# Attention of a token tower: values as stationary column tiles, P streaming, denominators of four batches in one piece

## The chip, the cores and the metric

The kernel runs on one core of a Trainium2 chip. The metric is the time of one execution on the device in microseconds (us); lower is better. Its engines are TensorE (PE in the rows; PEld is its weight load), VectorE (DVE), ScalarE (ACT), GpSimd (POOL) and the DMA queues, here those of SyncE (SP).

## What is computed

Three layers on 32 sequences ("batches") of 128 tokens, everything in float32:

```python
h = grad_of_soft_needleman_wunsch(theta, A)          # theta from embedded tokens, (32,128,128)
h = h + attention(layernorm(h))                      # below
h = h + moe(layernorm(h))                            # 8 experts, 2 per token, 128 -> 512 -> 128

def attention(x):                                    # x: (32, 128, 128), 8 heads of 16
    xh = layernorm(x).reshape(B, T, H, d)
    Q = einsum('bthd,hd->bht', xh, Wq); K = einsum('bthd,hd->bht', xh, Wk)   # one number per head and token
    V = einsum('bthd,hde->bhte', xh, Wv)
    P = softmax(-(Q[:, :, :, None] - K[:, :, None, :]) ** 2 / d ** 0.5, axis=-1)
    O = einsum('bhts,bhse->bhte', P, V)
    return O.transpose(0, 2, 1, 3).reshape(B, T, E) @ Wm + x
```

The change touches the attention alone: P V, the division by the softmax's denominators, and the way to the product with Wm. Wv and Wm are multiplied into one matrix beforehand, so that the "values" in the kernel are the normalised inputs themselves.

## The kernel before

The program has three stages: the alignment gradient (up to about 225 us), the attention with the routing to the experts (about 230 to 507 us, its last parts later), and 71 tiles of 128 rows for the experts.

The attention works on one batch per step, `n` in `STEPS_OF_ATTENTION` (-18 to 60). Every engine has its own list of pieces, written out by hand and executed in order; `pair(piece, n, ahead)` puts the piece for batch `n + ahead` in step `n`, `quad(piece, n, ahead)` a piece for four batches, where `n + ahead` is a multiple of four. `wait_ge` on a semaphore stops an engine with all that stands behind it; `need` is the same where the number is above zero.

TensorE in step `n`: `distances(n+2)` (differences of queries and keys of 8 heads, 128x1024, in PSUM banks 3 and 4, L614); `turn_and_attend(n)`: for each head a transpose of the exponentials of batch n (P, `sq`) into banks 5 and 6 (L634) and, with the turned P of batch n-1 (`pt`) as the stationary operand, the product with the head's 16 values and a column of ones (`va`, 17 columns) into bank 7 (L639), so that the denominator comes out beside the 16 numerators; then, in one step of four each, `turn_tokens` (L593), `gate_logits` (L677), `turn_heads` (four transposes of the normalised heads, L651), `ranks` (L685), `project` (queries and keys, four products on 32 output partitions each, L602), `turn_inputs` (L669), `merge` (product with Wm, L660).

VectorE in step `n`, in this order: `read_ranks`, `nearest(n+2)` (smallest distance of each row, L1323), `queries_keys` (L1313 to L1317), `residual` (adds the attention, L1346, then moments L1264 to L1269), `posterior` (L1257 to L1259), `first_moments`, `turned` (copy of half of the turned P for odd n, L1332), `second_norms` (L1284 to L1287, L1355), `first_norms` (L1284 to L1307), `normalise(n-1)` (reciprocal of the 8 denominators, L1339, multiply, L1340), `choose` (the two experts, L1361 to L1374), `places` (L1384 to L1398), `log_posterior` (L1248), `weights_low` (L1404, the first 16 steps), and in step 29 `early_tiles` (L1420 to L1433).

ScalarE in step `n`: `heads_high` (L923), `tokens_high`, `inputs`, `exponentials(n+1)` (8 heads, L910), `posterior`, `root_first`, `qk_high`, `values` (fills `va`, L892), `square(n+2)` (L903), `turned` (L916, for even n L918 too), `root_second`, `copy_inputs`, `gates`, `weights_high`.

GpSimd sends the routed rows (indirect DMA, L1041) and, before attention, sets constants. The first expert tile begins when attention is through (`experts_begin`, then `up`, L550); from step 33 on the tiles run between the last pieces of the routing.

Of the kernel before, what the change touches and what calls it, by code (L numbers as in the profile page):

```python
# [5 lines left out]
def tower(nc, tok_x, tok_y, we_t, w_proj, b_proj, w_gap, b_gap, iota66, wqk_pl, wv_bd, w_m, w_g, w_up, v_up, w_down,  # L6
# [27 lines left out]
    with ctx:  # L34
# [41 lines left out]
        nvt = sb("nvt", [128, NB])  # L76
        zdiag = sb("zdiag", [128, NB])
# [88 lines left out]
        on = [sb(f"on{k}", [T, 4, T]) for k in range(2)]  # L166
        ont = sb("ont", [128, 512])
# [10 lines left out]
        va = [sb(f"va{k}", [128, 4, NH, HD + 1]) for k in range(2)]  # L178
# [8 lines left out]
        rc = sb("rc", [128, 2, NH])  # L187
# [19 lines left out]
        yrow = [on[k // 4][:, k % 4, :] for k in range(4)]  # L207
# [79 lines left out]
        s_o = sem("s_o")  # L287
        s_on = sem("s_on")
        s_ontp = sem("s_ontp")
        s_ont = sem("s_ont")  # L290
# [256 lines left out]
        def _(pe):  # L547
# [70 lines left out]
            def turn_and_attend(n):  # L618
# [8 lines left out]
                if n > 0:  # L627
                    need(pe, s_pta, pta(n))
                    need(pe, s_ptd, ptd(n))
                    pe.wait_ge(s_va, q + 1)  # L630
                    need(pe, s_on, turned)
                for h in range(NH):
                    if n < NB:
                        last = nc.tensor.transpose(ps[:, 5 + h // 4, T * (h % 4):T * (h % 4) + T],  # L634
                                                   sq[n % 3][:, T * h:T * h + T], eye_sb[:])
                        if h == NH - 1:
                            last.then_inc(s_ptp, 1)
                    if n > 0:
                        m = nc.tensor.matmul(ps[:, 7, (HD + 1) * h:(HD + 1) * (h + 1)],  # L639
                                             pt[turned % 2][:, T * h:T * h + T], va[q % 2][:, k, h, :],  # L640
                                             start=True, stop=True)
                        if h == NH - 1:
                            m.then_inc(s_o, 1)

            def turn_heads(q):

                pe.wait_ge(s_on, 4 * q + 4)
                pe.wait_ge(s_xnt, min(q + 4, NQ))
                need(pe, s_x3t, q - 1)
                for k in range(4):  # L650
                    m = nc.tensor.transpose(ps[:, 0, T * k:T * k + T], on[q % 2][:, k, :], eye_sb[:])  # L651
                m.then_inc(s_ontp, 1)

            def merge(q):

                pe.wait_ge(s_ont, q + 1)
                need(pe, s_h1, q)
                for k in range(4):
                    c = slice(T * k, T * k + T)
                    m = nc.tensor.matmul(ps[:, 1, c], ont[:, c], wm_sb[:], start=True, stop=True)  # L660
                m.then_inc(s_rp, 1)

            def turn_inputs(q):

                pe.wait_ge(s_x3, q + 1)
                pe.wait_ge(s_ont, min(q + 2, NQ))
# [14 lines left out]
            def ranks(q):  # L681

                pe.wait_ge(s_msk, q + 1)
                pe.wait_ge(s_ont, min(q + 3, NQ))
# [899 lines left out]
```

## Time and profile before

| | us |
|---|---|
| median of 3 runs | 795.18 (794.44 to 795.98) |
| the profiled execution, its own time | 793.92 |
| its span, first to last instruction | 792.1 |
| TensorE matmul busy | 455.0 |
| VectorE busy | 529.8 |
| ScalarE busy | 384.6 |
| mean granted TensorE clock | 0.821 |

The busy times are shares of a span with three quite different stages, so none of them says by itself what sets the time.
### The profile page before, as it was taken

The page shows a single profiled execution, that of the slowest core. Times are in us where ns is not written, and L with a number is a line of the kernel's source. Part 1 is how long each engine was busy: PE and PEld are TensorE (multiplying, and loading weights), DVE is VectorE, ACT ScalarE, POOL GpSimd, SP SyncE. Part 2 cuts the span into 40 slices and gives each one's busy share as a digit, 9 for nine tenths or more (in the row PEclk, how much of TensorE's full clock was granted, in tenths as well). Part 3 has the DMA queues.
Part 4 walks back from the last instruction along what each step waited for, and adds up shares of the span by engine and source line. Part 5 has one row for each costly group of instructions (what it writes and reads, how often), then busy time and mean ns, then how long its engine had stood idle before and what let it go on. Part 6 is the DMA issues. An engine that isn't in the chain of part 4 may idle for free. (4 is left out here: it accounts for less than half of the span.)

```text
span 792.1 us, 12584 instructions
## 1 busy us (share of the span) xinstructions
PE 455.0 (57%) x2539; PEld 388.1 (49%) x2540; DVE 529.8 (67%) x1944; ACT 384.6 (49%) x1105; POOL 227.6 (29%) x416
## 2 busy tenths in 40 slices
PE   1300000000002589889799996868579999999960
PEld 0200000000001478678677885756457888888850
DVE  2789999999938866978977675546444444444425
ACT  1344544454401868677575674435324545445420
POOL 1054545454400000000403403343362333333330
PEclk9999999999999855555555555597689999999995
DMA  4387330403163222134200000111112111111119
GB/s 92 80 183 171 76 67 21 87 1 86 26 164 104 69 74 87 55 92 117 72 5 27 26 7 28 42 42 38 35 54 66 48 43 43 46 41 45 44 35 292
DMA packets 112835, 53.98 MB, mean 68 GB/s; under 512 B 56732, under 2 KB 108572, under 8 KB 112691
## 3 DMA queue, kind: packets, MB, share of 16 engines
q1 hardware_dynamic: 106222, 44.53, 22.8%
q0 software_dynamic: 4320, 8.47, 3.3%
q10 hardware_dynamic: 2237, 0.38, 0.3%
q8 instruction: 18, 0.29, 0.2%
q14 instruction: 38, 0.31, 0.1%
HBM read 29.61 MB, written 24.19 MB: 68 GB/s over the span
## 5 line engine op out<-in xcount | busy, mean ns | idle before, releaser
L1041 POOL DMA_INDIRECT xd_dram<-pay,slot x64 | 64.3, 1005 | 264.9 <-DVE pay L1398 247.8
L639 PEld LDWEIGHTS ps<-va,pt 128*128 128x128 f32 x512 | 128.6, 330 | 0.0
L634 PE MATMUL ps<-eye_sb,sq 128*128 128x128 f32 x256 | 109.7, 436 | 21.4 <-DVE on L1340 20.5
L1062 POOL DMA_INDIRECT y_dram<-on,dest x71 | 69.8, 983 | 143.0 <-DVE on L1479 103.1
L639 PE MATMUL ps<-va,pt 128*128 128x17 f32 x512 | 108.4, 294 | 0.0
L586 PE MATMUL ps<-zdiag,ones_f 32*128 32x32 f32 x2 | 0.6, 406 | 181.3 <-DVE zdiag L1228 181.3
L634 PEld LDWEIGHTS ps<-eye_sb,sq 128*128 128x128 f32 x256 | 83.5, 327 | 41.0 <-issue 35.6
L1457 DVE TENSOR_TENSOR sq<-sq,ps 128x512 f32<-128x512 f32 x71 | 48.8, 688 | 80.4 <-PE ps L552 51.6
L1025 POOL TENSOR_TENSOR D<-D 128x128 f32<-128x128 f32 x130 | 56.3, 433 | 119.4 <-DVE D L1174 59.9
L586 PEld LDWEIGHTS ps<-zdiag,ones_f 32*128 32x128 f32 x2 | 0.5, 308 | 181.4 <-DVE zdiag L1228 181.4
L954 ACT ACTIVATE sq<-ps 128x512 f32<-128x512 f32 x71 | 42.4, 598 | 93.5 <-PE ps L552 76.9
L725 PE MATMUL ps<-wdn,xnt 128*128 x568 | 79.5, 285 | 9.5 <-issue 5.4
L725 PEld LDWEIGHTS ps<-wdn,xnt 128*128 128x128 f32 x568 | 72.0, 199 | 13.2 <-issue 13.2
L910 ACT ACTIVATE sq<-sq,mn 128x128 f32<-128x128 f32 x256 | 77.9, 395 | 0.0
L831 ACT ACTIVATE D<-D 64x2 f32<-64x2 f32 (+1 forms) x154 | 31.3, 204 | 94.6 <-DVE D L1160 78.5
L1479 DVE TENSOR_SCALAR on<-ps,rowgate 128x128 f32<-128x128 f32 x71 | 24.9, 350 | 49.5 <-PE ps L725 31.1
L960 ACT ACTIVATE xnt<-ps 128x512 f32<-128x512 f32 x71 | 42.4, 597 | 18.8 <-remote 8.3
L1185 DVE TENSOR_TENSOR_SCAN D<-ps,D 128x64 f32<-128x64 f32 x130 | 45.5, 350 | 4.7
L1160 DVE TENSOR_TENSOR_SCAN D<-ps,D 128x64 f32<-128x64 f32 x130 | 44.1, 340 | 5.3 <-DMA D<-th_dram 4.5
L715 PE MATMUL ps<-eye_sb,sq 128*128 128x128 f32 x284 | 44.9, 283 | 4.6 <-issue 4.6
L903 ACT ACTIVATE sq<-ps 128x1024 f32<-128x1024 f32 x32 | 32.6, 1020 | 27.9 <-DVE mn L1325 21.2
L614 PE MATMUL ps<-kx,qs 32*128 32x512 f32 x64 | 37.2, 677 | 13.7 <-ACT sq L903 9.9
(218 smaller groups left out, 1154.5 us busy)
## 6 DMA issues: line engine op xcount, KB each, us to landing
stage<-xd_dram SPq DMA_DIRECT2D x71, 65.0 KB
D<-th_dram SPq DMA_DIRECT2D x16, 208.0 KB, 3.8
g_dram<-D SPq DMA_DIRECT2D x14, 208.0 KB, 4.2
x_dram<-D SPq DMA_DIRECT2D x14, 208.0 KB, 4.3
h0q<-g_dram SPq DMA_DIRECT2D x8, 256.0 KB, 3.0
gb<-g_dram SPq DMA_DIRECT2D x8, 256.0 KB, 3.4
xf<-x_dram SPq DMA_DIRECT2D x8, 256.0 KB, 3.1
xb<-x_dram SPq DMA_DIRECT2D x8, 256.0 KB, 3.7
```

The costliest lines, as they stand in the source:

```text
L634: last = nc.tensor.transpose(ps[:, 5 + h // 4, T * (h % 4):T * (h % 4) + T], sq[n % 3][:, T * h:T * h + T], eye_sb[:])
L639: m = nc.tensor.matmul(ps[:, 7, (HD + 1) * h:(HD + 1) * (h + 1)], pt[turned % 2][:, T * h:T * h + T], va[q % 2][:, k, h, :], start=True, s ...
L715: m = nc.tensor.transpose(ps[:, 5, T * n:T * n + T], hid[c % 2][:, T * n:T * n + T], eye_sb[:])
L725: m = nc.tensor.matmul(ps[:, 7, 0:E], hidt[c % 2][:, T * n:T * n + T], wdn[:, bass.ds(e, 1), n, :].rearrange("p e n -> p (e n)"), start=(n ...
L910: m = nc.scalar.activation(v, v, ACT.Exp, bias=mn[:, n % 3, h:h + 1], scale=-1.0 / HD ** 0.5)
L954: nc.scalar.activation(act_up[c % 2], ps[:, 3, :], ACT.Silu).then_inc(s_silu, 1)
L1025: pool.tensor_tensor(C3[:, k, 0:2, :], shifted(M, at, 1, 2), bass.AP(tensor=n.tensor, offset=n.offset, ap=[n.ap[0], [H, 1], [0, 2], [1, H] ...
L1041: pool.indirect_dma_start(xd_dram, bass.IndirectOffsetOnAxis(slot[:, q, j, k:k + 1], 0), pay[q % 2][:, k, j, :], None).then_inc(s_sc[2 * k ...
L1062: pool.indirect_dma_start(y_dram, bass.IndirectOffsetOnAxis(dest[:, c:c + 1], 0), yrow[c], None, bounds_check=2 * NB * T - 1, oob_is_err=F ...
L1160: nc.vector.tensor_tensor_scan(row(M, at), above(k), TH[:, s, :], cells(M, at, 0, 1), ALU.max, ALU.subtract).then_inc(s_row, 1)
L1185: nc.vector.tensor_tensor_scan(row(X, at), weights_of(i * ROWS + k)[:, 2, :], V[:, k % 2, :], cells(X, at, 0, 1), ALU.mult, ALU.add).then_ ...
L1457: V_.tensor_tensor(hid[c % 2], act_up[c % 2], ps[:, 4, :], ALU.mult).then_inc(s_hid, 1)
```

## The change

The values become the stationary operand, 32 columns wide: two heads share a column tile of TensorE, the even one in the first 16 columns, the odd one in the last 16, with zeros in the rest (`va` has 32 columns per head). The turned P streams (128 moving columns), so the numerators come out transposed: 128 partitions of heads and values, 128 tokens. The denominators come from a second set of eight products with constant stationaries (`spread_sb`), which add the denominators of four batches and eight heads into one piece of 128x128. The eight turns of batch n come first, all products of batch n-1 behind them. After four batches ScalarE copies numerators and denominators to SBUF (`numerators`), VectorE takes one reciprocal of 128x128 (`denominators`), TensorE spreads it over the 16 values of each head with constant masks (`spread`, four products), VectorE multiplies 128x512 (`normalise`), and `merge` takes that directly. `turn_heads`, `heads_high` and the reciprocal and multiply of every batch go. `merge` stands one step later, `residual` and `second_norms` on VectorE and `root_second` on ScalarE one step earlier or later as the diff shows. GpSimd sets the new constants.

```diff
-        on = [sb(f"on{k}", [T, 4, T]) for k in range(2)]
-        ont = sb("ont", [128, 512])
+        rden = sb("rden", [128, T])
+        heads_sb = sb("heads_sb", [128, 4, T])
+        ybuf = sb("ybuf", [T, 4, T])
+        ont = [sb(f"ont{k}", [128, 5 * T]) for k in range(2)]
...
-        va = [sb(f"va{k}", [128, 4, NH, HD + 1]) for k in range(2)]
+        va = [sb(f"va{k}", [128, 4, NH, 2 * HD]) for k in range(2)]
...
                     pe.wait_ge(s_va, q + 1)
-                    need(pe, s_on, turned)
-                for h in range(NH):
-                    if n < NB:
+                    if k == 0:
+                        need(pe, s_num, 2 * q)
+                    if k == 3:
+                        need(pe, s_h1, q)
+                if n < NB:
+                    for h in range(NH):
                         last = nc.tensor.transpose(ps[:, 5 + h // 4, T * (h % 4):T * (h % 4) + T],
                                                    sq[n % 3][:, T * h:T * h + T], eye_sb[:])
-                        if h == NH - 1:
-                            last.then_inc(s_ptp, 1)
-                    if n > 0:
-                        m = nc.tensor.matmul(ps[:, 7, (HD + 1) * h:(HD + 1) * (h + 1)],
-                                             pt[turned % 2][:, T * h:T * h + T], va[q % 2][:, k, h, :],
-                                             start=True, stop=True)
-                        if h == NH - 1:
-                            m.then_inc(s_o, 1)
-
-            def turn_heads(q):
-
-                pe.wait_ge(s_on, 4 * q + 4)
-                pe.wait_ge(s_xnt, min(q + 4, NQ))
-                need(pe, s_x3t, q - 1)
+                    last.then_inc(s_ptp, 1)
+                if n > 0:
+                    for h in [*range(0, NH, 2), *range(1, NH, 2)]:
+                        bank, at = (1, 0) if k == 3 else (7, T + T * k)
+                        nc.tensor.matmul(ps[16 * (h - h % 2):16 * (h - h % 2) + 32, bank, at:at + T],
+                                         va[q % 2][:, k, h, :], pt[turned % 2][:, T * h:T * h + T],
+                                         start=(k in (0, 3) and h % 2 == 0), stop=(k == 3 and h % 2 == 1))
+                    for h in [*range(0, NH, 2), *range(1, NH, 2)]:
+                        m = nc.tensor.matmul(ps[16 * (h - h % 2):16 * (h - h % 2) + 32, 7, 0:T],
+                                             spread_sb[:, 2 * k + h % 2, :], pt[turned % 2][:, T * h:T * h + T],
+                                             start=False, stop=(k == 3 and h % 2 == 1))
+                    m.then_inc(s_o, 1)
+
+            def spread(q):
+
+                pe.wait_ge(s_rden, q + 1)
+                pe.wait_ge(s_num, 2 * q + 2)
                 for k in range(4):
-                    m = nc.tensor.transpose(ps[:, 0, T * k:T * k + T], on[q % 2][:, k, :], eye_sb[:])
-                m.then_inc(s_ontp, 1)
+                    m = nc.tensor.matmul(ps[:, 1, T * k:T * k + T], heads_sb[:, k, :], rden[:], start=True, stop=True)
+                m.then_inc(s_bc, 1)
 
             def merge(q):
 
-                pe.wait_ge(s_ont, q + 1)
-                need(pe, s_h1, q)
+                pe.wait_ge(s_on, q + 1)
...
-                pe.wait_ge(s_on, NB)
+                pe.wait_ge(s_num, 2 * NQ)
...
-                quad(turn_heads, n, -5)
+                quad(spread, n, -5)
                 quad(ranks, n, -14)
                 quad(project, n, 6)
                 quad(turn_inputs, n, -11)
-                quad(merge, n, -7)
+                quad(merge, n, -6)
...
-            def heads_high(q):
-                act.wait_ge(s_ontp, q + 1)
-                need(act, s_rp, q)
-                nc.scalar.activation(ont[:], ps[:, 0, :], ACT.Copy).then_inc(s_ont, 1)
+            def numerators(q):
+                act.wait_ge(s_o, 4 * q + 4)
+                need(act, s_rp, q - 1)
+                nc.scalar.activation(ont[q % 2][:, 0:4 * T], ps[:, 7, :], ACT.Copy).then_inc(s_num, 1)
+                nc.scalar.activation(ont[q % 2][:, 4 * T:5 * T], ps[:, 1, 0:T], ACT.Copy).then_inc(s_num, 1)
...
-                quad(heads_high, n, -6)
...
-                quad(root_second, n, -9)
+                quad(numerators, n, -4)
+                quad(root_second, n, -8)
...
+            pool.memset(spread_sb[:], 0.0)
             pool.memset(ones_f[:], 1.0).then_inc(s_init, 1)
             pool.wait_ge(s_init, 1)
+            for j in range(8):
+                pool.memset(spread_sb[:, j, j::8], 1.0)
...
-                pool.memset(va[r][:, :, :, HD:HD + 1], 1.0).then_inc(s_consts, 1)
+                pool.memset(va[r][:], 0.0).then_inc(s_consts, 1)
+            pool.wait_ge(s_const, 16 * 10)
+            for k in range(4):
+                eye = eye_sb[:, 2 * k:2 * k + 1]
+                of_heads = bass.AP(tensor=eye.tensor, offset=eye.offset, ap=[eye.ap[0], [32, 4], [1, 2], [0, HD]])
+                m = pool.tensor_copy(heads_sb[:, k, :].rearrange("p (c j d) -> p c j d", j=2, d=HD), of_heads)
+            m.then_inc(s_consts, 1)
...
-            def normalise(n):
-                q, k = n // 4, n % 4
-                dve.wait_ge(s_o, n + 1)
-                need(dve, s_ontp, q - 1)
-                o = ps[:, 7, 0:NH * (HD + 1)].rearrange("p (h d) -> p h d", d=HD + 1)
-                link(V_.reciprocal(rc[:, 1, :], o[:, :, HD]))
-                V_.tensor_tensor(on[q % 2][:, k, :].rearrange("p (h d) -> p h d", d=HD), o[:, :, 0:HD],
-                                 over(rc[:, 1, :], HD), ALU.mult).then_inc(s_on, 1)
+            def denominators(q):
+                dve.wait_ge(s_num, 2 * q + 1)
+                need(dve, s_bc, q)
+                V_.reciprocal(rden[:], ont[q % 2][:, 0:T]).then_inc(s_rden, 1)
+
+            def normalise(q):
+                dve.wait_ge(s_bc, q + 1)
+                V_.tensor_tensor(ont[q % 2][:, T:5 * T], ont[q % 2][:, T:5 * T], ps[:, 1, :], ALU.mult).then_inc(s_on, 1)
...
                 pair(nearest, n, 2)
+                quad(normalise, n, -5)
                 quad(queries_keys, n, 4)
-                quad(residual, n, -8)
+                quad(residual, n, -7)
                 quad(posterior, n, 11)
                 quad(first_moments, n, 11)
                 pair(turned, n, 0)
-                quad(second_norms, n, -10)
+                quad(second_norms, n, -9)
                 quad(first_norms, n, 9)
-                pair(normalise, n, -1)
+                quad(denominators, n, -4)
                 quad(choose, n, -13)
```

## Rows read from the trace of the kernel before

**Rows 1.** Table by windows: busy us of each engine, clock, DMA share, GB/s.
```profile
269.20:297.65 28.45, 23.24 (x117) 19.97 (x117) 21.68 (x57) 21.55 (x55) 0.00 (x0) 0.52 0.24 72
297.65:325.84 28.19, 26.53 (x129) 22.54 (x128) 20.95 (x56) 21.18 (x55) 0.00 (x0) 0.50 0.27 79
325.84:357.19 31.35, 27.29 (x142) 23.41 (x141) 26.09 (x83) 24.45 (x65) 0.00 (x0) 0.55 0.24 71
357.19:390.57 33.38, 27.41 (x143) 23.51 (x142) 29.29 (x105) 22.09 (x59) 5.19 (x4) 0.55 0.39 103
390.57:421.65 31.08, 29.27 (x144) 25.12 (x143) 25.90 (x98) 19.83 (x54) 8.01 (x9) 0.50 0.06 18
421.65:450.15 28.50, 26.19 (x140) 22.52 (x139) 19.10 (x72) 19.57 (x53) 8.07 (x9) 0.56 0.06 20
450.15:476.17 26.02, 24.75 (x132) 21.70 (x131) 17.13 (x70) 17.02 (x43) 6.15 (x8) 0.57 0.05 16
476.17:507.66 31.49, 21.88 (x122) 20.32 (x122) 17.40 (x84) 10.61 (x31) 8.38 (x9) 0.55 0.10 29
```

**Rows 2.** Timeline of TensorE in step 13.
```profile
357.19 1.22 PE L614 MATMUL ps<-kx,qs 32*128 32x512 f32 x2
...
362.62 1.09 PE L651 MATMUL ps<-eye_sb,on 128*128 128x128 f32 x4
```

**Rows 3.** Timeline of VectorE in the quad of steps 13 to 16.
```profile
359.79 0.69 DVE L1257 TENSOR_TENSOR xf<-xf,h0q 128x512 f32<-128x512 f32 x1
...
364.23 0.20 DVE L1339 RECIPROCAL rc<-ps 128x8 f32<-128x8 f32 x1
...
364.67 0.18 DVE L1369 COPY lg<-ps 128x32 f32<-128x32 f32 x1
...
367.52 0.68 DVE L1404 TENSOR_TENSOR vup_lo<-stage,vup_hi 128x512 fp32r<-128x512 f32 x1
...
369.46 0.16 DVE L1284 TENSOR_TENSOR nwt<-r 128x4 f32<-128x4 f32 x1
...
371.29 0.20 DVE L1339 RECIPROCAL rc<-ps 128x8 f32<-128x8 f32 x1
...
376.18 0.69 DVE L1332 COPY pt<-ps 128x512 f32<-128x512 f32 x1 [2.30 <-PE ps L634]
...
388.62 0.68 DVE L1346 TENSOR_TENSOR thf<-thf,ps 128x512 f32<-128x512 f32 x1
...
390.73 0.21 DVE L1339 RECIPROCAL rc<-ps 128x8 f32<-128x8 f32 x1
```

**Rows 4.** Timeline of TensorE in step 16.
```profile
388.80 1.84 PE L677 MATMUL ps<-wg_sb,x3t 128*128 128x8 f32 x8 [4.01 <-issue]
```

**Rows 5.** Timeline of TensorE at the projection in step 2.
```profile
281.51 0.66 PE L602 MATMUL ps<-xnt,wqk_sb 128*32 128x128 f32 x8
282.10 1.22 PE L614 MATMUL ps<-kx,qs 32*128 32x512 f32 x2
```

**Rows 6.** Timeline of TensorE in steps 11 and 12.
```profile
345.44 1.09 PE L669 MATMUL ps<-eye_sb,pay 128*128 128x128 f32 x4
346.33 1.91 PE L660 MATMUL ps<-wm_sb,ont 128*128 128x128 f32 x8
348.18 1.00 PE L614 MATMUL ps<-kx,qs 32*128 32x512 f32 x2
```

**Rows 7.** Timeline of TensorE: turns of batch 0, without products between them.
```profile
264.33 1.97 PE L634 MATMUL ps<-eye_sb,sq 128*128 128x128 f32 x8
```

**Rows 8.** Page, costliest groups: busy us, mean ns of one, idle before.
```profile
L903 ACT ACTIVATE sq<-ps 128x1024 f32<-128x1024 f32 x32 | 32.6, 1020 | 27.9 <-DVE mn L1325 21.2
```

**Rows 9.** Timeline of VectorE in step 3.
```profile
287.49 0.69 DVE L1332 COPY pt<-ps 128x512 f32<-128x512 f32 x1 [2.71 <-PE ps L634]
```

**Rows 10.** Timeline in steps 29 and 31.
```profile
485.01 0.60 ACT L916 ACTIVATE pt<-ps 128x512 f32<-128x512 f32 x1 [4.74 <-remote]
...
495.59 0.45 PE L634 MATMUL ps<-eye_sb,sq 128*128 128x128 f32 x1 [4.82 <-DVE on L1340]
```

More of the change, by code:

```diff
@@ L76, in tower @@
         nvt = sb("nvt", [128, NB])
+        spread_sb = sb("spread_sb", [128, 8, 2 * HD])
         zdiag = sb("zdiag", [128, NB])
@@ L186, in tower @@
         mn = sb("mn", [128, 3, NH])
-        rc = sb("rc", [128, 2, NH])
+        rc = sb("rc", [128, NH])
         lg = sb("lg", [128, 4, NX])
@@ L206, in tower @@
         xrow = [stage[k // 2][:, ROW * (k % 2):ROW * (k % 2) + ROW] for k in range(4)]
-        yrow = [on[k // 4][:, k % 4, :] for k in range(4)]
+        yrow = [ybuf[:, k, :] for k in range(4)]
         xcol_hi = [sb(f"xcol_hi{k}", [128, T], fr)[:, :] for k in range(2)]
@@ L287, in tower @@
         s_o = sem("s_o")
+        s_num = sem("s_num")
+        s_rden = sem("s_rden")
+        s_bc = sem("s_bc")
         s_on = sem("s_on")
-        s_ontp = sem("s_ontp")
-        s_ont = sem("s_ont")
         s_rp = sem("s_rp")
@@ L657, in merge @@
-                need(pe, s_h1, q)
+                pe.wait_ge(s_on, q + 1)
                 for k in range(4):
                     c = slice(T * k, T * k + T)
-                    m = nc.tensor.matmul(ps[:, 1, c], ont[:, c], wm_sb[:], start=True, stop=True)
+                    m = nc.tensor.matmul(ps[:, 1, c], ont[q % 2][:, T + T * k:2 * T + T * k], wm_sb[:], start=True, stop=True)
                 m.then_inc(s_rp, 1)
@@ L665, in turn_inputs @@
                 pe.wait_ge(s_x3, q + 1)
-                pe.wait_ge(s_ont, min(q + 2, NQ))
                 need(pe, s_rkc, q)
@@ L683, in ranks @@
                 pe.wait_ge(s_msk, q + 1)
-                pe.wait_ge(s_ont, min(q + 3, NQ))
+                pe.wait_ge(s_xnt, min(q + 6, NQ))
                 nc.tensor.matmul(ps[:, 0, 0:32], below_sb[:], msk[:, :, :].rearrange("p b e -> p (b e)"),
@@ L765, in _ @@
             pe.wait_ge(s_const, 16 * 10)
-            pe.wait_ge(s_consts, 5)
+            pe.wait_ge(s_consts, 6)
             pe.wait_ge(s_wraw, 1)
@@ L891, in values @@
                 act.wait_ge(s_xn, q + 1)
-                nc.scalar.activation(va[q % 2][:, :, :, 0:HD], xn[q % 2][:].rearrange("p b (h d) -> p b h d", d=HD),
+                act.wait_ge(s_consts, 5)
+                v = va[q % 2][:]
+                nc.scalar.activation(bass.AP(tensor=v.tensor, offset=v.offset,
+                                             ap=[v.ap[0], [4 * HD, 2 * NH], [3 * HD, 2], [1, HD]]),
+                                     xn[q % 2][:].rearrange("p b (c j d) -> p (b c) j d", j=2, d=HD),
                                      ACT.Copy).then_inc(s_va, 1)
@@ L1322, in nearest @@
                 need(dve, s_p, n - 2)
-                link(V_.tensor_reduce(rc[:, 0, :], ps[:, 3:5, :].rearrange("p a (h s) -> p (a h) s", s=T),
+                link(V_.tensor_reduce(rc[:], ps[:, 3:5, :].rearrange("p a (h s) -> p (a h) s", s=T),
                                       AX.X, ALU.min, apply_absolute_value=True))
-                V_.scalar_tensor_tensor(mn[:, n % 3, :], rc[:, 0, :], 1.0 / HD ** 0.5, rc[:, 0, :],
+                V_.scalar_tensor_tensor(mn[:, n % 3, :], rc[:], 1.0 / HD ** 0.5, rc[:],
                                         ALU.mult, ALU.mult).then_inc(s_mn, 1)
```

## The prediction

> **What bounds the kernel now.** I first read the table by windows, cut where every fourth block of distances starts: eight stretches that I call quads [rows 1]. They are the attention stage. In quads 5 and 21 TensorE (the PE column) is busy for over nine tenths of the stretch, in quads 13 and 17 VectorE for 29.3 of 33.4 and 25.9 of 31.1 us; the granted clock is 0.50 to 0.57, so nearly all of it runs at the lower level, 1.2 GHz. (A quad is named by its first step: 1, 5, 9, ..., 29. Quad 29 reaches to the first expert tile.) What follows is a chain in the order of the program, so an earlier end of attention moves the rest forward by as much.
>
> Next the timeline of TensorE in a step: the turns and the old attend products run from the end of the distances, 358.4, to 362.62, about 4.2 us [rows 2]. Of the six instructions of a head three load 128 columns; the products, 17 columns wide, are short. Then VectorE's timeline of quad 13 [rows 3]: from 357.19 on it stands still only for 2.30 us before the copy at 376.18, and TensorE waits 4.01 us for it at the gate logits [rows 4]. So quads 13 and 17 hang on VectorE's order; 5, 21 and 25 mostly on TensorE; 1 and 29 on waits in both.
>
> **The change part by part.**
>
> *Attend products.* Eight products (stationary P, moving 17 columns) become sixteen with 32-column stationaries and 128 moving columns, on four column tiles, behind the eight turns instead of among them. The queries-and-keys projection has just that shape: four such products, two passes each, took 0.66 us [rows 5]; the merge's eight passes over the full array, 128 moving columns too, took 1.91 [rows 6], 0.22 apart and a tail of 0.15 to 0.2. So 0.66 is two waves of 0.22 and a tail: the four tiles do run side by side. Sixteen are eight waves: 1.76 us. Eight turns in a row: 1.97 us with their tail, some 1.75 without [rows 7]. New block 3.5 instead of 4.2 us: 0.75 saved per step at this clock. Besides, the turned copies may start 2.0 us after the block begins, not 4.2. Bounds for the sixteen: 0.9 us (all at 2.4 GHz) and 2.6 us (64 instructions at the projection's own 16 in 0.66 us, if that were a limit of issue). I take 1.76, the nearest row.
>
> The rule that speaks against it: the Trainium skill, TensorEngine Tiling (Array Packing), Key Properties, says that a change of tiling mode drains TensorE. The trace does not show such a cost: the distances began at 282.10, before the projection's last pass had ended at 282.17 [rows 5]. By the rule two changes a step would each lay open a tail of at most 0.22 us, and the sum below would be about 3 us worse; I go by the row.
>
> *Spread instead of turned heads.* Four transposes (1.09 us [rows 2]) become four full products; the merge has their shape, 1.91 [rows 6]: +0.8 us per quad on TensorE.
>
> *VectorE's arithmetic.* Four times reciprocal and multiply, 0.44 us each (364.23 to 364.67 [rows 3]), go: 1.76. In come a product over 128x512, as the copy of that size 0.69, and a reciprocal over 128x128, between 0.20 (that of 8 columns) and 3.2 (sixteen times that); it stands after the queries and keys, where VectorE next waits for TensorE anyway. I take 0.8. Gain about 0.3, within the error.
>
> *ScalarE.* One 0.6 us copy becomes one of that size and a smaller one, behind the last attend of a quad; the first turns of the next quad wait for both. About 0.9 us, mostly under the gate logits. I take 0.7 in quad 5 and nothing elsewhere; a gain is excluded, since work is only added; the upper end is 0.9 in each quad.
>
> *GpSimd's memsets and head masks* stand before attention and in the first microseconds, where that engine is idle; I cost them at nothing (price if not covered: below 5 us, once).
>
> *What moves on VectorE.* This decides. In the first step of a quad the new normalise stands directly behind the nearest-key reduction and waits for the spread, which TensorE does after distances, turns and attends of that step. Behind it in VectorE's queue stand posterior, moments, the odd turned copy (for which TensorE's next turns wait), now also second_norms, and choose. Time S of the spread's end after the quad's start: distances 1.1, turns 1.75, attends 1.76, spread 1.9, tail 0.24: 6.75 us at the low clock. But that is dense streaming, and the row of dense work shows what it does: transposes from 345.44, merge from 346.33, then distances in 1.00 us [rows 6] instead of 1.22 [rows 2]: the clock went to the high level in the midst of them, some 3.3 us after the dense run began. So at 3.3 us the sixteen are a third done, the rest takes 0.6 us and the spread 1.0: S is about 5.2. At the high level throughout, with all of these halved but the hops, it would be some 3.9.
>
> **The sum, quad by quad.** *Quads 13 and 17* [rows 3]: the reduction ends 2.6 us after the start, so VectorE waits S - 2.6 = 2.6; normalise +0.7; old normalise -0.44; second_norms (369.46 to 371.29) +1.83 ahead of choose: 4.7 later at the end of choose. From there to the copy at 376.18 it took 8.66. Now: weights 0.6 and reduction 1.33 (367.52 to 369.46), the square 1.02 [rows 8], distances 1.22, the next reduction 1.33 and hops, 3.7 in all, residual 2.1 (388.62 to 390.73; it has moved ahead of that copy): 7.75, so -0.9. One more old normalise -0.44. Net +3.3 each, +6.6.
>
> *Quads 5 and 9*: the odd copy of the first step comes 3.3 us later; the two steps after it have 0.75 less on TensorE each and copies that start sooner, but the residual 2.1 ahead of the next odd copy: +0.7 each, +1.4.
>
> *Quads 21 and 25*: no posterior behind normalise. TensorE saves 4 x 0.75 - 0.8 = 2.2 at most; VectorE's longer path (the wait, and second_norms ahead of choose) eats some of it, I take 0.5 and 0.8: -1.7 and -1.4.
>
> *Quad 1*: no normalise yet. The odd copy at 287.49 waited 2.71 us for the turns [rows 9]; with turns first that wait goes and the chain behind it (first norms, next reduction, square) comes forward; with three blocks shorter by 0.75: -2.7 - 2.3 = -5.0.
>
> *Quad 29*: TensorE's last turns waited 4.82 us at 495.59 for a normalise that stood behind choose and the early table [rows 10]; that wait is gone. I give back 0.7 for the numerators' copies and the reciprocal, which now stand between the last attend and the first expert tile. -4.1. (The copy at 485.01 waited 4.74 us for something the profile doesn't name [rows 10]; I leave it in.)
>
> Sum: 6.6 + 1.4 - 3.1 - 5.0 - 4.1 = -4.2 us. Against the profiled execution's 793.92 (span 792.1 and 1.8 around it) that is 789.7; the median of the runs shown is 795.18, 1.3 above it, so for a median of runs 790.9, 0.5% faster. Six quads hang on S, and quad 29 partly: one microsecond of S is about 6.5 us of time.
>
> **The rivals.** *The clock stays low.* One mechanism: VectorE, stopped in normalise until the spread. With S = 6.75 it costs 1.55 x 6.5 = 10 us more: +6, 801. It decides for slower from S = 5.9 on. For it: the granted clock was 0.50 in most of attention [rows 1], quads 13 and 17 begin with TensorE just out of a wait of 4 us [rows 4], and issue-bound attends would do the same. Against: the dense row of before [rows 6].
>
> *The clock rises for good.* TensorE has no 17-column products any more, and the granted clock goes to 0.8 or more. S = 3.9: -8.5 us; the two quads that TensorE leads get another 1.5 each: -16, 779. Against: three dense microseconds lifted the clock once [rows 6], and the quad around them still has a mean of 0.55 [rows 1].
>
> *The change does nothing on balance*: VectorE's order sets the middle quads, and what 1 and 29 gain is what 13 and 17 lose (with S near 5.8): 794 to 796.
>
> *The tiles don't run side by side*: 32 passes of 0.22 make 7 us per step, 3.5 more on TensorE than now: +100 us. The projection's row [rows 5] excludes nearly all of it.
>
> **How the numbers follow.** A measurement tells this kernel from no change at about 0.2%, 1.6 us. Sum as worked out (786 to 793): 0.45. Clock up for good (774 to 785): 0.17. No change on balance: 0.15. Clock low or issue-bound (797 to 806): 0.21. Serial tiles: 0.02. Faster: 0.45 x 0.9 + 0.17 = 0.57; slower 0.24; same 0.19. The range leaves out the serial tiles and half of each outer case: 779 to 803; the likeliest case's own is 786 to 793.
>
> **What would show it.** Right: quads 13 and 17 some 3 us longer, quad 1 and the tail shorter; VectorE idle 2 to 3 us before normalise, released by the spread; turns of one step in a row, attends in 1.0 to 1.8 us, granted clock between 0.6 and 0.8 in attention. Wrong: attends above 2.5 us; normalise that doesn't wait; quads 21 and 25 that don't shrink (then a copy or ScalarE led them); first turns of a quad waiting for ScalarE's numerators; second_norms waiting for the sends of an earlier quad, which end near it in the short quads.

## The result, and the profile after

The changed kernel takes 810.85 us (median of 8 runs, 807.88 to 812.8) against 795.29 us for the kernel before (8 runs): a ratio of 1.0192, 95% interval 1.0172 to 1.0213. It is 15.6 us slower, where 790.9 had been forecast, and outside the range. The profiled execution has a span of 808.6 us, 16.5 longer than before's 792.1.

The table by windows of the changed kernel, cut again at the distances of steps 1, 5, 9, ..., 29 and ending with the first expert tile (columns as in [rows 1]):

```profile
269.04:290.97 21.93, 14.82 (x180) 10.57 (x181) 19.03 (x49) 20.26 (x53) 0.00 (x0) 0.84 0.28 83
290.97:321.62 30.65, 20.43 (x197) 15.15 (x197) 22.62 (x61) 21.18 (x55) 0.00 (x0) 0.72 0.24 70
321.62:355.25 33.63, 22.79 (x208) 17.30 (x209) 26.80 (x71) 25.24 (x67) 0.00 (x0) 0.70 0.25 76
355.25:392.00 36.75, 21.49 (x212) 16.19 (x211) 28.76 (x98) 22.21 (x60) 5.22 (x4) 0.78 0.35 94
392.00:427.35 35.35, 20.39 (x211) 15.33 (x211) 25.84 (x91) 19.75 (x55) 7.70 (x9) 0.79 0.05 16
427.35:456.16 28.81, 22.25 (x207) 16.64 (x206) 18.84 (x65) 19.35 (x54) 7.51 (x9) 0.74 0.06 19
456.16:482.54 26.38, 18.81 (x199) 14.07 (x199) 15.80 (x60) 16.24 (x43) 5.63 (x7) 0.82 0.05 17
482.54:510.46 27.92, 20.09 (x194) 16.03 (x194) 17.23 (x75) 13.52 (x36) 7.53 (x9) 0.68 0.10 28
```

Against [rows 1], quad by quad, with the forecast in brackets: -6.5 (-5.0), +2.5 (+0.7), +2.3 (+0.7), +3.4 (+3.3), +4.3 (+3.3), +0.3 (-1.7), +0.4 (-1.4), -3.6 (-4.1). The sum is +3.0 where -4.2 was forecast. TensorE is less busy than before in every quad, by 1.8 to 8.9 us, and the time still grew: what is lost stands in waits.

But attention explains only 3 of 16.5 us. The first expert tile starts 2.8 us later than before, the second 13.3 us: the two are 15.7 us apart, where they were 5.2 apart before (507.66 and 512.81). VectorE's timeline of the changed kernel at these tiles shows why:

```profile
510.84 0.69 DVE L1363 TENSOR_TENSOR ont<-ont,ps 128x512 f32<-128x512 f32 x1 [1.71 <-PE ps L661]
...
520.37 1.12 DVE L1377 TENSOR_SCALAR pay<-thf,mv,r 128x128 f32<-128x128 f32 x4 [8.10 <-issue]
521.40 0.19 DVE L1391 COPY lg<-ps 128x32 f32<-128x32 f32 x1
...
524.09 0.19 DVE L1395 TENSOR_TENSOR msk<-ohk 128x32 bf16<-128x32 f32 x1
...
524.27 0.68 DVE L1479 TENSOR_TENSOR sq<-sq,ps 128x512 f32<-128x512 f32 x1
```

L1377 is `second_norms` of batch quad 6 (batch quad q is the batches 4q to 4q+3; a quad without that word is a stretch, named by its first step). It overwrites the `pay` buffer that the rows of batch quad 4 are sent from. GpSimd's timeline has the first and the last of those eight sends:

```profile
508.94 0.96 POOL L1063 DMA_INDIRECT xd_dram<-pay,slot  x1 [18.26 <-DVE pay L1420]
...
517.80 0.96 POOL L1063 DMA_INDIRECT xd_dram<-pay,slot  x1 [0.30 <-DMA xd_dram<-pay,slot]
```

So VectorE stands still until the last send has landed, and `choose` of batch quad 5 (L1391 to L1396) and tile 0's product (L1479) are queued behind it. TensorE waits for the mask at the ranks, with the merge and tile 1 behind:

```profile
510.46 0.77 PE L554 MATMUL ps<-wup_hi,xcol_hi 128*128 x1
...
524.34 0.21 PE L693 MATMUL ps<-msk,below_sb 128*128 128x32 bf16 x1 [11.04 <-DVE msk L1395]
...
526.12 0.77 PE L554 MATMUL ps<-wup_hi,xcol_hi 128*128 x1
```

In the kernel before the same wait existed, a step later, with tile 1's product and the next ranks behind it but not `choose`; the forecast has no row of it. VectorE's timeline there:

```profile
507.33 0.18 DVE L1369 COPY lg<-ps 128x32 f32<-128x32 f32 x1
...
515.77 1.12 DVE L1355 TENSOR_SCALAR pay<-thf,mv,r 128x128 f32<-128x128 f32 x4 [3.41 <-issue]
```

There `choose` of batch quad 5 began at 507.33, ahead of the wait. `second_norms` of batch quad 7 waits too in the changed kernel (6.96 us, the start at 548.49), and not before: there the tiles fall another 2.2 us back. The rest of the 3 us behind the second tile comes near the twentieth, where the run with the second norms a step later loses time as well; its cause was not looked for.

The forecast's own quad 13, TensorE and then VectorE after the change (answers to [rows 2, 3, 6]):

```profile
355.25 1.22 PE L618 MATMUL ps<-kx,qs 32*128 32x512 f32 x2
356.40 1.97 PE L641 MATMUL ps<-eye_sb,sq 128*128 128x128 f32 x8
358.30 1.07 PE L647 MATMUL ps<-pt,va 128*32 128x128 f32 x16
359.15 0.66 PE L651 MATMUL ps<-pt,spread_sb 128*32 128x128 f32 x16
359.74 1.16 PE L661 MATMUL ps<-rden,heads_sb 128*128 128x128 f32 x8
360.83 0.73 PE L618 MATMUL ps<-kx,qs 32*128 32x512 f32 x2
366.31 1.94 PE L641 MATMUL ps<-eye_sb,sq 128*128 128x128 f32 x8 [4.76 <-DVE pt L1354]
```

```profile
360.94 0.69 DVE L1363 TENSOR_TENSOR ont<-ont,ps 128x512 f32<-128x512 f32 x1 [3.00 <-PE ps L661]
...
365.37 0.69 DVE L1354 COPY pt<-ps 128x512 f32<-128x512 f32 x1
...
366.76 1.11 DVE L1377 TENSOR_SCALAR pay<-thf,mv,r 128x128 f32<-128x128 f32 x4
```

The reader is to see the mechanism that the forecast described: normalise (L1363) is released by the spread (L661), and posterior, moments and the odd copy (365.37) come after it, so that TensorE's next turns wait 4.76 us for that copy. The attends (L647, L651) go from 1.07 to 0.66 us: the clock rises in their midst. In quad 5 it did not rise in time:

```profile
290.97 1.19 PE L618 MATMUL ps<-kx,qs 32*128 32x512 f32 x2 [3.18 <-ACT sq L915]
292.66 1.94 PE L641 MATMUL ps<-eye_sb,sq 128*128 128x128 f32 x8 [0.49 <-ACT ont L936]
294.52 1.08 PE L647 MATMUL ps<-pt,va 128*32 128x128 f32 x16
295.38 1.08 PE L651 MATMUL ps<-pt,spread_sb 128*32 128x128 f32 x16
296.39 1.82 PE L661 MATMUL ps<-rden,heads_sb 128*128 128x128 f32 x8
298.13 0.73 PE L618 MATMUL ps<-kx,qs 32*128 32x512 f32 x2
```

Here everything up to the spread runs at the low level, the clock rises within the spread, and the next distances run at the high level. Normalise starts 7.3 us after the quad's start in quads 5 and 9, 5.7 in 13, 6.6 in 17, 7.2 in 21, 8.0 in 25 and 10.0 in 29.

### The profile page after: what moved, and what is told of

Same layout as the page of the kernel before. It is cut to its first block and busy times, and to the rows that moved or that the text cites. A ratio compares the mean times of both kernels' runs of the same rounds, so it can differ in the third digit from the quotient of the medians.

```text
span 808.6 us, 13621 instructions
## 1 busy us (share of the span) xinstructions
PE 410.0 (51%) x3083; PEld 330.7 (41%) x3084; DVE 527.6 (65%) x1896; ACT 384.6 (48%) x1113; POOL 230.2 (28%) x429
## 5 line engine op out<-in xcount | busy, mean ns | idle before, releaser
L1084 POOL DMA_INDIRECT y_dram<-ybuf,dest x71 | 69.9, 984 | 144.8 <-DVE ybuf L1501 108.2
L1479 DVE TENSOR_TENSOR sq<-sq,ps 128x512 f32<-128x512 f32 x71 | 48.8, 687 | 87.0 <-PE ps L556 57.0
L641 PE MATMUL ps<-eye_sb,sq 128*128 128x128 f32 x256 | 49.8, 359 | 32.5 <-DVE pt L1354 28.5
L641 PEld LDWEIGHTS ps<-eye_sb,sq 128*128 128x128 f32 x256 | 39.8, 185 | 47.7 <-issue 47.7
L1345 DVE TENSOR_REDUCE rc<-ps 128x8 f32<-128x1024 f32 x32 | 39.0, 1218 | 24.0 <-PE ps L618 24.0
L1501 DVE TENSOR_SCALAR ybuf<-ps,rowgate 128x128 f32<-128x128 f32 x71 | 24.9, 350 | 43.5 <-PE ps L733 31.5
L723 PE MATMUL ps<-eye_sb,sq 128*128 128x128 f32 x284 | 44.6, 282 | 3.7 <-ACT xnt L973 2.8
L618 PE MATMUL ps<-kx,qs 32*128 32x512 f32 x64 | 28.7, 535 | 27.5 <-ACT sq L915 20.7
L554 PE MATMUL ps<-wup_hi,xcol_hi 128*128 x71 | 36.9, 520 | 8.3 <-issue 6.7
```

The lines of the kernel that those rows point to most:

```text
L554: nc.tensor.matmul(dst, a[0], b[0], start=first, stop=False)
L723: m = nc.tensor.transpose(ps[:, 5, T * n:T * n + T], hid[c % 2][:, T * n:T * n + T], eye_sb[:])
L1084: pool.indirect_dma_start(y_dram, bass.IndirectOffsetOnAxis(dest[:, c:c + 1], 0), yrow[c], None, bounds_check=2 * NB * T - 1, oob_is_err=F ...
L1479: V_.tensor_tensor(hid[c % 2], act_up[c % 2], ps[:, 4, :], ALU.mult).then_inc(s_hid, 1)
```

## The experiments

Two theories were set against each other. **A**: moving the second norms one step earlier put a wait for sends in front of `choose`. **B**: VectorE, stopped in normalise until the spread, holds up posterior, moments and the odd copy. The rival to both: TensorE has more to do. The kernel before was run again beside each of the runs and took 795.5 to 796.2 us there; differences to the changed kernel are of medians, and by the ratios to before they come out up to 1.9 us smaller or 0.8 larger.

**The second norms a step later again.**

```diff
-                quad(second_norms, n, -9)
+                quad(second_norms, n, -10)
```

> The changed kernel with one edit undone: VectorE's second norms stand a step later again (offset -10, as before), behind choose, so no longer in front of it while they wait for an earlier quad's sends. Theory A (the second norms of batch quad 6, stopped 8.10 us at 520.37 with choose of quad 5, tile 0's work and TensorE's ranks queued behind them, are most of the loss): 8 to 11 us less than the changed kernel, 800 to 803 us; choose of quad 5 ends near 515 instead of 524 us; the first and second expert tile start some 5 us apart as before, not 15.6. Theory B (VectorE's stop in normalise is most of the loss): at most 3 us less, about 808. Rival (TensorE has more work and sets the end): no change, 810.

Measured: 795.24 us, ratio to before 1.0001 (0.9977 to 1.0026). That is 15.6 us less than the changed kernel, 4.6 more than A's upper figure. `choose` of batch quad 5 is ahead of the wait again, and the wait is 3.83 us, against 3.41 in the kernel before; VectorE's timeline:

```profile
506.92 0.18 DVE L1391 COPY lg<-ps 128x32 f32<-128x32 f32 x1
...
515.33 1.12 DVE L1377 TENSOR_SCALAR pay<-thf,mv,r 128x128 f32<-128x128 f32 x4 [3.83 <-POOLq L1078]
```

The two tiles start 5.5 us apart (505.93 and 511.39). The surplus over the expectation lies in attention: quads 13, 17, 21 and 25 are 1.3, 1.4, 2.5 and 1.9 us shorter than in the changed kernel, quad 29 1.6 longer. There the second norms wait for nothing; they only stand ahead of `choose`.

**The same edit alone, in the kernel before.**

```diff
-                quad(second_norms, n, -10)
+                quad(second_norms, n, -9)
```

> The kernel before with one edit of the change alone: second norms a step earlier (offset -9), ahead of choose. Theory A: the second norms of quad 6 wait in step 33 for the sends of quad 4, which end near 515.8 us, with choose of quad 5 and tile 0's product behind them, and the time grows by 6 to 10 us, to 801 to 805; the second tile starts that much later, the first does not. If A is wrong (the stop before the second tile comes only with the rest of the change): within 2 us of 795.

Measured: 813.43 us, ratio 1.0254 (1.0228 to 1.028), 18 us slower (20 by the ratio), where 6 to 10 had been expected. This one line of the diff makes the old kernel a little slower than the whole change made it. Its table by windows, for quads 9, 13, 17, 21 and 25:

```profile
326.59:359.75 33.16, 28.96 (x141) 25.07 (x141) 26.08 (x83) 24.24 (x63) 0.00 (x0) 1.00 0.24 67
359.75:394.90 35.15, 27.75 (x144) 23.98 (x143) 29.39 (x105) 22.52 (x60) 5.19 (x4) 0.88 0.36 98
394.90:427.74 32.84, 27.93 (x144) 24.18 (x143) 26.01 (x98) 19.94 (x54) 8.01 (x9) 0.55 0.05 17
427.74:457.12 29.38, 24.90 (x140) 21.50 (x139) 18.41 (x67) 18.75 (x50) 7.04 (x8) 0.60 0.05 17
457.12:486.01 28.89, 24.20 (x131) 21.40 (x131) 17.93 (x75) 17.66 (x46) 6.79 (x8) 0.58 0.05 17
```

Against [rows 1]: +1.8, +1.8, +1.8, +0.9, +2.9. The forecast's 1.83 us for the second norms ahead of `choose` is about what quads 13 and 17 pay, but quads 9, 21 and 25 pay as well, so that the first tile too is late, against the expectation: the quads of attention are 9.5 us longer in all. Then comes the wait for the sends with 8.3 us more between the two tiles than in before:

```profile
526.44 1.11 DVE L1355 TENSOR_SCALAR pay<-thf,mv,r 128x128 f32<-128x128 f32 x4 [7.93 <-POOLq L1056]
527.47 0.19 DVE L1369 COPY lg<-ps 128x32 f32<-128x32 f32 x1
```

**A third `pay` buffer,** which takes away the reason to wait and leaves the place.

```diff
-        pay = [sb(f"pay{k}", [128, 4, 2, ROW]) for k in range(2)]
+        pay = [sb(f"pay{k}", [128, 4, 2, ROW]) for k in range(3)]
...
-                need(dve, s_sent, q - 1)
+                need(dve, s_sent, q - 2)
```

(`pay[q % 2]` becomes `pay[q % 3]` everywhere; `copy_inputs` and `sent` follow.)

> The changed kernel with a third buffer for the rows that are sent (pay), so that the second norms of a batch quad wait for the sends of the quad three earlier, not two; their step stays where the change put it (-9, ahead of choose). It parts the two halves of theory A. If the wait for the sends is what the gap before the second expert tile and the later ones are made of: that gap goes from 15.7 back to about 5 us, choose of quad 5 ends near 516, and the time falls by 10 to 13 us, to 798 to 801; attention up to the first tile stays (510.5). If it is the place ahead of choose alone (1.8 us per quad): no more than 2 us less.  Rival (the second norms then wait for something else in that step, the places or ranks): 4 to 6 us less.

Measured: 802.72 us, ratio 1.008 (1.0053 to 1.0107): 8.1 us less than the changed kernel, under the 10 to 13 that were expected. The wait is gone, and the tiles are 7.6 us apart (511.70, 519.27) instead of 15.7:

```profile
513.48 1.11 DVE L1377 TENSOR_SCALAR pay<-thf,mv,r 128x128 f32<-128x128 f32 x4
514.51 0.18 DVE L1391 COPY lg<-ps 128x32 f32<-128x32 f32 x1
```

So of the 15.6 us that the place of the second norms costs, about 8 are the wait for sends and about 7.5 are the place ahead of `choose` (by the ratios 9 and 6).

**Normalise behind the odd copy.**

```diff
-                quad(normalise, n, -5)
                 quad(queries_keys, n, 4)
...
                 pair(turned, n, 0)
+                quad(normalise, n, -5)
```

> The changed kernel with normalise moved on VectorE, within its step, from directly behind the nearest-key reduction to behind posterior, first moments and the odd turned copy, so that these no longer wait for the spread. Theory B (posterior, moments and the odd copy stand behind normalise, and TensorE waits 4.8 to 5.3 us for that copy in the second step of quads 5, 9, 13, 17): those four waits go, quads 5 to 17 get 2 to 4 us shorter each, 8 to 14 us in all, 797 to 803. Theory A alone: the wait for the sends stays, so 809 to 812. Rival (another wait takes its place: merge now waits for the late normalise): 2 to 4 us less, 807.

Measured: 795.49 us, ratio 1.0017 (0.999 to 1.0044): 15.4 us less, a little more than B expected (13.9 by the ratios). Quads 5, 9, 13 and 17 are 4.2, 3.9, 2.6 and 3.5 us shorter than after the change (26.47, 29.73, 34.16 and 31.82), and the wait of TensorE for the odd copy in quad 13 falls from 4.76 to 1.02 us. TensorE's timeline there:

```profile
354.79 1.06 PE L641 MATMUL ps<-eye_sb,sq 128*128 128x128 f32 x8 [1.02 <-DVE pt L1354]
359.70 0.19 PE L693 MATMUL ps<-msk,below_sb 128*128 128x32 bf16 x1 [2.84 <-DVE msk L1395]
```

The wait for the sends stays, as it should (8.67 us). The merge does not wait, as the rival had it, but the ranks do: 2.84 us here for the mask of `choose`, which now stands behind the late normalise, where it was 0.85 in the changed kernel. So a part of what the odd copy gains is lost again.

**The spread ahead of the turns,** with normalise where the change put it.

```diff
                 pair(distances, n, 2)
+                quad(spread, n, -5)
                 if 0 <= n <= NB:
                     turn_and_attend(n)
...
-                quad(spread, n, -5)
```

> The changed kernel with the spread on TensorE put ahead of the turns and attends of its step, directly behind the distances, so that normalise is released some 2 to 3.5 us after the start of a quad instead of 5.7 to 7.9. By the forecast's figure of 6.5 us for each microsecond of that delay, over 20 us less would follow, which is more than the delayed run (normalise behind the odd copy) gave back, 15.4; so theory B expects 8 to 14 us less, 797 to 803, the turns coming 1 to 2 us later being the price. Rival (TensorE's order is the limit: what VectorE gains the later turns and copies lose): within 3 us of 811. If the reciprocal is not ready at the start of the step, TensorE stalls there and it gets slower.

Measured: 794.05 us, ratio 0.9976 (0.9959 to 0.9992): 16.8 us less, more than the upper bound of 14. The grouped view by line has normalise in the changed kernel, and then here (instructions, busy us, mean ns, idle before):

```profile
L1363 DVE TENSOR_TENSOR ont<-ont,ps 128x512 f32<-128x512 f32 x8 | 5.5, 688 | 31.0 <-PE ps L661 24.6 <-remote 6.4
```

```profile
L1363 DVE TENSOR_TENSOR ont<-ont,ps 128x512 f32<-128x512 f32 x8 | 5.5, 686 | 5.1 <-issue 3.9 <-PE ps L661 1.2
```

25.9 us of standing still are gone and 16.8 us of time: 0.65 us for each, with the later turns, the price of this order, in it.

**The denominators' products twice** (the denominators come out doubled, the attention output halved).

```diff
-                    for h in [*range(0, NH, 2), *range(1, NH, 2)]:
+                    for i, h in enumerate(2 * [*range(0, NH, 2), *range(1, NH, 2)]):
```

> The changed kernel with each step's eight denominator products issued twice (the denominators come out doubled, so the output is another): 256 products of 128 columns more, 0.5 to 0.9 us of TensorE per step by the rows of after. Theory A and B (VectorE's order and the wait for the sends set the time, TensorE mostly waits): 4 to 9 us more, since the second half of the products also stands between the distances and the spread in six quads; rival (the sixteen products per step are themselves what made the change slower): 16 to 28 us more. At nearly no change (under 3 us) a dense TensorE would have raised its clock and paid for them.

Measured: 821.83 us, ratio 1.031 (1.0269 to 1.035): 11 more (9.4 by the ratios), between the range of A and B and that of the rival, so the total alone decides nothing. Where it goes does. Table by windows, quads 5, 9 and 29:

```profile
291.40:321.91 30.51, 19.67 (x261) 15.18 (x261) 22.63 (x61) 21.11 (x55) 0.00 (x0) 0.78 0.25 70
321.91:355.49 33.58, 22.18 (x272) 17.48 (x272) 26.80 (x71) 25.36 (x67) 0.00 (x0) 0.75 0.26 77
...
489.99:522.85 32.86, 23.46 (x257) 19.11 (x258) 17.64 (x75) 13.47 (x36) 8.64 (x10) 0.63 0.10 28
```

In quads 5 and 9 thirty-two more products (64 instructions) cost nothing: TensorE is even a little less busy than with half as many of them, at a higher granted clock. The price is paid later: 1.1 to 1.6 us in quads 13, 17 and 21, 3.3 in 25 and 4.9 in 29, where VectorE is busy for little more than half of the time. So the products are not what made quads 5 and 9 slower than before. In 13 and 17 eight more per step cost 1.6 and 1.3 us, where the change had cost 3.4 and 4.3; that the change's own products there are the lesser part is inferred from this, not shown.

**Both moves together** (second norms at -10, normalise behind the odd copy).

> Both edits of the two runs beside this one: second norms a step later, normalise behind the odd turned copy. If A and B are separate causes their gains add: 787 to 795 us, at or under the kernel before (795.3). If only A counts: 800 to 803. If the two overlap (the sends of quad 4 are only late because attention is): 797 to 800.

Measured: 774.65 us, ratio 0.9761 (0.9731 to 0.9791): 36.2 us less than the changed kernel, 5 more than the sum of the two, and well under the 787 to 795 that were expected. They are separate causes. Why they more than add was not tested; in the profiled executions the surplus is 3 us.

**Both moves and the third buffer.**

> Second norms a step later, normalise behind the odd turned copy, and the third pay buffer: the fastest so far (774.7) without the 3.8 us that its second norms of quad 6 still waited for the sends at the second tile. If that wait sets the tiles behind it: 770 to 773; if the ranks and places of quads 5 and 6 are the next in line: 773 to 775.

Measured: 776.73 us, ratio 0.9756 (0.9725 to 0.9786), no different from the run without it, where 770 to 775 had been expected. With the second norms behind `choose`, the 3.8 us that they still wait hold up nothing.

**The second norms later and the spread first.**

> The changed kernel with the second norms a step later and the spread ahead of the turns; normalise keeps its place directly behind the nearest-key reduction. If the two causes are separate their gains add as in the run with both moves: 774 to 779 us (811 less 15.6 and 16.8, and up to 4 less because an attention that ends sooner also sends sooner). If the spread ahead of the turns gains only through the sends: 783 to 790.

Measured: 771.79 us, ratio 0.9709 (0.9674 to 0.9745), below the expectation. The early spread gains without the late normalise.

**Both moves and the spread first.**

> Second norms a step later, normalise behind the odd copy, and the spread ahead of the turns as well. Where normalise is late there is nothing to gain from an early spread in quads 5 to 17, but in quads 21, 25 and 29, which have no posterior, normalise still waited 3.1, 1.1 and 5.7 us for it: 770 to 774 us if these waits are on the path; 776 to 780 if the turns that come 1 to 2 us later cost more.

Measured: 768.12 us, ratio 0.9655 (0.962 to 0.969), under the expectation and the fastest version found, 28 us or 3.5% under the kernel before (796.13 us on that chip). Its last four quads by windows:

```profile
378.36:407.88 29.52, 21.12 (x211) 16.33 (x210) 25.69 (x91) 19.86 (x55) 8.00 (x9) 0.73 0.06 20
407.88:432.51 24.63, 18.20 (x207) 14.02 (x207) 18.79 (x65) 19.53 (x54) 7.69 (x9) 0.85 0.07 23
432.51:454.46 21.95, 18.40 (x200) 14.05 (x199) 15.74 (x60) 16.12 (x42) 5.43 (x7) 0.83 0.07 20
454.46:479.87 25.41, 18.30 (x193) 15.47 (x194) 17.49 (x75) 13.36 (x36) 8.08 (x9) 0.75 0.12 34
```

Against [rows 1] these are 1.6, 3.9, 4.1 and 6.1 us shorter: the gain that the forecast looked for in quads 21 to 29, and more. In quads 13 and 17 VectorE is busy for 28.6 of 32.4 and 25.7 of 29.5 us; there it is nearly full.

**The residual, too, behind the odd copy.** The line `quad(residual, n, -7)` moves behind `pair(turned, n, 0)` and the late normalise, once without and once with the early spread.

> Second norms a step later and normalise behind the odd copy, and the residual with its moments too behind the odd turned copy of its step, where the change put it ahead. The forecast charged the residual 2.1 us per quad in front of that copy. If it is on the path: 5 to 10 us under the run with both moves, 765 to 770; if the copy waits for the turns anyway or VectorE is simply full: 773 to 776.

> All four orders together: second norms a step later, normalise and residual behind the odd copy, spread ahead of the turns. If VectorE's order in the quads is what is left: 763 to 772 us; if VectorE is full in quads 9 to 17 (26 to 29 us busy of 29 to 32): 772 to 777.

Measured: 777.7 us, ratio 0.9775 (0.9737 to 0.9813), against 0.9761 without this edit; and 772.12 us, ratio 0.9716 (0.9679 to 0.9753), against 0.9655. Each interval overlaps that of the run without the edit; a gain of 5 us is excluded, and the second of the two rather loses (all its four runs are above all four of the run without it). In these versions the 2.1 us of the residual ahead of the odd copy were not on the path; the changed kernel itself was not run with it.

## Why the prediction was wrong

*The step that failed* is the end of its first part: what follows attention "is a chain in the order of the program, so an earlier end of attention moves the rest forward by as much". That took the expert tiles as a fixed tail and left the change's effect in steps 33 and 34 without a price. 10.5 of the 16.5 us arose there, between the first two tiles, and some 3 more behind them. Of the 20 us by which the forecast missed the measured time, the quads make about 7 (-4.2 forecast, +3.0 measured) and what follows them about 13. The wait for an earlier quad's sends was named, but only in the last sentence, as something that would show the prediction wrong. It had a row: in before, L1355 already waited 3.41 us until 515.77, while `choose` of batch quad 5 started at 507.33. One step earlier, the wait is some 8 us and comes ahead of `choose`, of tile 0's product and of the ranks. The run with this edit alone shows it.

*The same edit's other half was right in size and wrong in number.* 1.83 us per quad for the second norms ahead of `choose` was charged to quads 13 and 17 and half guessed ("I take 0.5 and 0.8") in 21 and 25. Alone in the old kernel it cost 1.8, 1.8, 1.8, 0.9 and 2.9 us in quads 9 to 25; taken back in the changed kernel it gave 1.3, 1.4, 2.5 and 1.9 in quads 13 to 25. (`merge`, too, stands one step earlier after the change, as the offsets -7 and -6 of the diff say, not later, as the text on the change has it.)

*S was undersized.* Forecast 5.2 us from quad start to spread's end; measured, to the start of normalise, 5.7 in quad 13 and 6.6 to 8.0 in 5, 9, 17, 21 and 25, 7.0 in the mean of the six. The clock did rise, but in quad 13 only in the midst of the attends, in 5 and 9 not before the spread had begun, where the forecast had let it rise 3.3 us after the start. So S lies at the 6.75 of the rival "the clock stays low"; its 801 us are still 10 short of the measured time, since it too has nothing for the tail. In quads 5, 9 and 29 the first turns also wait some 0.5 us for ScalarE's numerators, which the forecast had listed as a sign of error and priced at 0.7 in quad 5 alone. VectorE's wait grew less than S, to 3.0 to 5.3 us in quads 5 to 25 against 2.6 forecast: in quad 5 the reduction itself ended 4.2 us after the quad's start, behind the new reciprocal. The price of a microsecond of S (6.5 us over six quads) looks too high: the early spread took 25.9 us of waiting away and gave 16.8, but its later turns are in that figure. (For the high level throughout, the forecast's terms halved make an S of 3.5, not its 3.9; only the price of one rival hangs on that.)

*The change of tiling mode is not free.* The turns and the spread use TensorE as one array (`128*128` in the rows), the values and denominators as four column tiles (`128*32`). In quad 5, at the low level, a pass of the turns starts 0.21 us after the one before, but the first value product (294.52) starts 0.35 us after the last turn, which is in the changed kernel's timeline of TensorE, cut out alone:

```profile
294.17 0.42 PE L641 MATMUL ps<-eye_sb,sq 128*128 128x128 f32 x1
```

The sixteen passes of the values (two per product) reach to the denominators, of the same mode, in 0.86 us; the sixteen of the denominators reach to the spread, of another, in 1.01. So it is all through the attention (255 to 505 us): 0.35 us from the last turn to the first value product in each of the 19 places at the low level, and 0.20 in each of the 12 at the high one, where passes of one mode are 0.11 apart. A change adds 0.14 us at the low level and 0.09 at the high one. The Trainium skill (TensorEngine Tiling (Array Packing), Key Properties) says that changing the tiling mode drains TensorE. The trace agrees with that, with 0.14 us added. The forecast read [rows 5] as free of such a cost, because the next group starts before the end that the profile gives the pass before; but these ends are modelled, and passes of one mode overlap by more. The term is small: two changes make 0.3 us of S at the low level.

*What was right.* Quads 13 and 17 got longer (+3.4 and +4.3 against +3.3) by the terms that were named: taking the second norms back gave 1.3 and 1.4 us there, taking normalise out of the way 2.6 and 3.5. The forecast's +3.3 also holds 2.1 for the residual, which was not on the path in the last versions, so its closeness may be luck in part. Quad 1 got shorter (-6.5 against -5.0): its odd copy no longer waits for the turns. Quad 29 fits in number (-3.6 against -4.1) more than in mechanism: the turns' waits for the old normalise are gone (the 4.82 us of the forecast and one of 3.59 that it did not name), but one of 3.71 for the odd copy has come (494.09), behind a normalise that waited 6.38. The four column tiles do run side by side: values and denominators together take 1.9 us at the low level and 1.1 at the high one, against 1.76 and 0.9 forecast; serial tiles would have made 7. The reciprocal over 128x128 took 0.94 us (0.8 taken), normalise 0.69, the granted clock lay between 0.68 and 0.84 (0.6 to 0.8 expected). Quads 21 and 25 did not shrink, which had been listed as a sign of error; what led them was `choose` behind the second norms and the wait in normalise, not a copy or ScalarE: with both gone, in the fastest version, they are 3.9 and 4.1 us shorter than before.

*The rival "no change on balance"* came within 3 us of the quads' sum (+3.0), though quads 5 and 9 lost as well as 13 and 17, and it too reckoned no further than the first tile.

## What to carry to other kernels

When a step is moved in an order written by hand, list each of its waits at every place where it will now run, the ramp at the end of a stage above all, and ask what is queued behind it there; a wait of 3.4 us that stood behind `choose` became one of 8 us ahead of it, one step earlier, ahead of the work that the next stage was waiting for. A consumer that needs another engine's late product belongs behind whatever doesn't need it, or its producer ahead: either order gave back 14 to 17 us, and only then did the cheaper products show. A change that comes out slower may hold a faster version: three lines of order stood between +1.9% and -3.5%.

## What the runs showed of the hardware that had not been expected

Doubling the denominators' products in quads 5 and 9 left TensorE no busier: 19.67 and 22.18 us for 261 and 272 instructions, against 20.43 and 22.79 for 197 and 208, at granted clocks of 0.78 and 0.75 against 0.72 and 0.70. In quad 5 the two sets of denominators take 1.64 us, but the spread behind them 1.16, at the high level, where it took 1.82 in the changed kernel, and the next distances begin 7.07 us after the quad's start against 7.16. There the higher level has paid for the added products; nothing else was run on it.

The granted clock in a table by windows does not always tell at which level products run. In the old kernel with early second norms it reads 1.00 in quad 9, and TensorE's timeline there has

```profile
326.59 1.22 PE L614 MATMUL ps<-kx,qs 32*128 32x512 f32 x2
```

the same 1.22 us for the distances as in before, where the clock of a quad reads 0.55 [rows 1, 2]. This trace has no record of the clock before 383 us (that of before has them from 267 us on), and where there is none the table reads 1.00. The durations are the surer reading.
